# Softmax attention: in each step of the TensorE stream, the filler moves from behind the values to between scores and values

**Profiler page.** The page is one execution under the profiler, slowest core; times in us unless marked ns, Lnnn a source line. Parts: engine busy times, 40 slices in busy tenths (PEclk is TensorE's granted clock), DMA queues, the critical chain, the costliest instruction groups (busy, mean ns, idle before and its releaser), DMA issues.

```text
span 2932.3 us, 69167 instructions; the slowest of 8 cores (2895.1 to 2932.3 us)
## 1 busy us (share of the span) xinstructions
PE 2802.7 (96%) x25922; PEld 1521.7 (52%) x25922; DVE 1009.8 (34%) x1868; ACT 1636.1 (56%) x1905; POOL 1029.6 (35%) x1127
## 2 busy tenths in 40 slices
PE   4999999999999999999999998999999989999999
PEld 3566666666666654444444444554445444444444
DVE  5222225422222223222222214666656522222222
ACT  5999999988888895232222223555445432222222
POOL 5544445544444352122242212233324432232221
PEclk9999999999999999999999999999999999999999
DMA  5131123222222157523563133122115361443210
GB/s 151 31 65 34 45 65 87 60 55 71 49 73 78 47 128 174 159 65 94 107 121 82 58 85 110 58 73 73 66 58 116 62 140 59 104 99 93 68 61 37
DMA packets 106240, 239.21 MB, mean 82 GB/s; under 512 B 21888, under 2 KB 42432, under 8 KB 105920
## 3 DMA queue, kind: packets, MB, share of 16 engines
q1 hardware_dynamic: 77392, 173.65, 18.4%
q0 software_dynamic: 28528, 61.14, 13.4%
HBM read 211.92 MB, written 67.11 MB: 95 GB/s over the span
## 4 chain that ended last, share of the span: by engine, by line
PE 86%; DVE 5%; issue 3%; DMA 2%; ACT 2%; another core or an unknown queue 0%; POOL 0%; SPq 0%; DVEq 0%; ACTq 0%; POOLq 0%
PE wide L1080 15%; PE wide L1058 15%; PE bank L995 10%; PE wide L975 9%; PE wide L1111 8%; PE bank L941 7%; PE wide L1132 6%; PE bank L1235 4%; PE bank L952 4%; PE bank L945 4%; PE bank L1132 1%; ACT e_sb L1598 1%; DVE qsub L1508 1%; PE bank L868 1%; PE wide L868 1%
## 5 line engine op out<-in xcount | busy, mean ns | idle before, releaser
L1598 ACT ACTIVATE e_sb<-wide 128x1024 bf16<-128x1024 f32 x1024 | 973.6, 1034 | 97.9 <-PE wide L975 66.3
L1080 PE MATMUL wide<-h_sb,w2s 128*128 128x512 bf16 x2048 | 455.5, 381 | 2.9 <-ACT rs_sb L1633 2.9
L1058 PE MATMUL wide<-f_xnT,w1s 128*128 128x512 bf16 x2048 | 450.1, 380 | 6.0 <-ACT h_sb L1606 6.0
L1606 ACT ACTIVATE h_sb<-wide,b1f 128x512 bf16<-128x512 f32 x256 | 175.7, 687 | 481.9 <-PE wide L1058 478.6
L995 PE MATMUL bank<-v_h,e_sb 128*128 128x65 bf16 x8192 | 350.1, 194 | 15.9 <-issue 8.6
L995 PEld LDWEIGHTS bank<-v_h,e_sb 128*128 128x128 bf16 x8192 | 287.2, 98 | 127.0 <-issue 126.5
L975 PE MATMUL wide<-q_h,k_h 64*128 64x256 bf16 x4096 | 325.1, 274 | 18.8 <-ACT e_sb L1598 14.4
L1058 PEld LDWEIGHTS wide<-f_xnT,w1s 128*128 128x128 bf16 x2048 | 200.4, 98 | 248.8 <-issue 10.0
L1080 PEld LDWEIGHTS wide<-h_sb,w2s 128*128 128x128 bf16 x2048 | 199.3, 98 | 235.3 <-issue 7.1
L519 POOL TENSOR_TENSOR rt<-rsw,sin_t 128x512 bf16<-128x512 bf16 x128 | 148.0, 1157 | 363.5 <-DMA rsw<-raw 363.5
L1633 ACT ACTIVATE rs_sb<-wide,b2f 128x512 bf16<-128x512 f32 x128 | 87.7, 687 | 323.0 <-PE wide L1080 323.0
(11 more groups left out here) (252 smaller groups left out, 3356.2 us busy)
## 6 DMA issues: line engine op xcount, KB each, us to landing
f_xt<-xs SPq DMA_DIRECT2D x64, 512.0 KB, 4.3
x_res<-xin SPq DMA_DIRECT2D x48, 512.0 KB, 5.0
rsw<-raw SPq DMA_DIRECT2D x512, 32.0 KB, 1.9
xs<-x_res SPq DMA_DIRECT2D x32, 512.0 KB, 3.3
xs<-f_xt SPq DMA_DIRECT2D x32, 512.0 KB, 4.9
b_xt<-xs SPq DMA_DIRECT2D x32, 512.0 KB, 3.3
xs<-b_xt SPq DMA_DIRECT2D x32, 512.0 KB, 2.6
yout<-f_xt SPq DMA_DIRECT2D x32, 512.0 KB, 4.9
```

The lines of the kernel that those rows point to most:

```text
L1058: ins = t.matmul(half[fc % 2], f.w1[s][:, c, fc * 128:(fc + 1) * 128], f.xnT[G % 2][:, c, :], start=(c == 0), stop=(c == NCH - 1))
L1080: ins = t.matmul(half[2 + jc % 2], f.w2[s][fc // 8][:, fc % 8, jc * 128:(jc + 1) * 128], f.h[:, fc, :], start=(fc == 0), stop=(fc == NFC - 1))
L1598: a.activation(e_sb[i % NE][:], wide[i % 3][:].rearrange("p a b -> p (a b)"), AF.Exp, scale=INV_SCALE_A).then_inc(sm["ex"], N("ex", i))
L1606: a.activation(F_[n].h[:, fc, :], half[fc % 2], AF.Gelu, bias=b1f[:, s, fc:fc + 1]).then_inc(sm["hev"], N("hev", (n, G, fc)))
```

**Starting point.**

- time, median of 3 runs: 2930.19 us (2929.74 to 3250.59)
- profiled execution: time 2933.97 us, span 2932.3 us
- spans of the cores: 2895.1 to 2932.3 us
- mean granted clock of TensorE by core: 0.989 to 0.995
- PE busy: 2802.7 us, 96% of the span
- ACT busy: 1636.1 us, 56%
- DVE busy: 1009.8 us, 34%
- ACT exponentials (L1598), 1024: 973.6 us busy, 97.9 us idle ahead of them, 66.3 of it for the scores

**Computes.**

```python
# S = 2048, D = 1024, 16 heads of 64; per core 2 sequences
xn = layernorm(x)
q, k, v = rope(xn @ Wq.T + bq), rope(xn @ Wk.T + bk), xn @ Wv.T + bv
scores = softmax(einsum('bhqd,bhkd->bhqk', q, k) / sqrt(D))
out = einsum('bhqk,bhkd->bhqd', scores, v)
x = x + out @ Wo.T
```

**Modification.** In each step the filler now stands ahead of the values. What is computed, the buffers, the other engines' programs and their order are the same.

```diff
@@ -1025,13 +1025,13 @@
             if 2 * w + 3 < nt:
                 pe_scores(t, 2 * w + 2)
                 pe_scores(t, 2 * w + 3)
-            if w > 0:
-                pe_values(t, 2 * w - 2)
-                pe_values(t, 2 * w - 1)
             if w < nt // 2:
                 unit, lo, hi = fillers(w)
                 if unit:
                     pe_unit(t, unit, lo, hi)
+            if w > 0:
+                pe_values(t, 2 * w - 2)
+                pe_values(t, 2 * w - 1)
```

**Predicted.** The prediction took TensorE, with ScalarE close behind, to bound the attention stage. Its terms, 49 + 22 + 26 + 3 = 100 us of added time, gave 3030 us, range 2980 to 3065.

**Outcome.** Run time went up by 2.9%.

The changed kernel takes 3015.61 us (median; 3011.86 to 3016.69 in three of the four runs) against 2931.86 us before: 84 us more, a ratio of 1.0287 with a 95% interval of 1.0269 to 1.0305.

A forecast was written before the change was run, and what follows sets the result against it.

The forecast's parts named there:

- That only waits could change the time: Attention stage: TensorE's work is only reordered, so the change acts through waits.
- Which wait, and how often: Steps with w % 4 == 0: TensorE's new unit waits for VectorE to empty the filler's bank, 81 times.
- The wait at full size: TensorE's stand before a new filler unit when nothing absorbs it: 1.4 us each.
- The 0.18 us set between normalization and emptying: VectorE's gap between its two works, about 0.18 us of the 2.5 us from values' start to TensorE's release.
- iterations 8 to 13: Attention iterations where nothing absorbs TensorE's wait for the bank: 35 x 1.4 = 49 us.
- That ScalarE would cover a part in iterations 0 to 5: Scores issued ahead of the filler feed ScalarE during the wait, leaving 0.9 us each: 24 x 0.9 = 22 us.
- The other 22 steps: The remaining 22 of the 81 waits for the bank, at about 1.2 us each: 26 us.
- The later release of `e_sb` tiles: Tiles come free a filler (1.0 us) later, so exponentials can start later: some 3 us in all.
- The way to the other side: Early scores feed ScalarE, TensorE catches up in low-filler steps, two thirds of stalls vanish: about 2965 us; within 2%, chance 0.14.

**Why the prediction was right, and where terms of it were off.**

The main cause of the 84 us: in the 81 steps with w % 4 == 0 in which a unit of filler ends, TensorE now finishes the filler first and the values second, while VectorE still takes the values' normalization first and the emptying of the filler's bank second. VectorE stands with a full bank before it until the values are done, and TensorE's next unit, which needs that one bank, waits about 1.0 us. With VectorE's two works exchanged and nothing else, the changed kernel took 2941 us (two runs) for 3016, against 2926 to 2935 of the kernel before on that chip. With the same exchange made to the kernel before, it took 3013 us, a ratio of 1.028: the mismatch turned round, and the same loss.

The Trainium skill, in "PSUM — Partial Sum Buffer", section "Engine vs sequencer instructions", says that the queues of ScalarE, VectorE and GpSimd are strictly first in, first out. This case's trace agrees: in a step whose filler was finished at 1216.46 us, VectorE stayed idle until the values let it start the normalization (L1287) at 1217.07, and emptied the filler's bank only at 1217.69, behind the normalization.

Point by point:

- That only waits could change the time, TensorE's work being the same: right. PE was busy 2801.4 us for 2802.7, and 81 of the 84 us came in the attention stage.
- Which wait, and how often: right. 84 waits of TensorE for an emptied bank, 84.8 us in all, where 81 steps were counted from the plan.
- The wait at full size, forecast 1.4 us: too long, the term that was mis-sized. The trace has 1.09 us. From the start of the values to the next filler the forecast summed 2.5 us; it took 2.22 (1216.30 to 1218.52). The 0.18 us set between normalization and emptying was not there: VectorE began to empty the bank at 1217.69, 0.08 us ahead of the listed end of the normalization. That 0.18 came from a place where VectorE had waited for the filler. So iterations 8 to 13, forecast 35 x 1.4 = 49 us, lost 30.4 us (from the first transposes of iteration 8 to those of iteration 14: 428.5 us before, 458.9 after), 0.87 us a step.
- That ScalarE would cover a part in iterations 0 to 5, 24 x 0.9 = 22 us: this step failed, and the number came near by luck. From the transposes of iteration 0 to the first of iteration 6, over 22 of the 24 steps, the loss was 21.8 us (342.1 us before, 363.9 after), 0.99 us each, practically the whole wait; over the six iterations whole, by the starts of their scores, it was 26.0 us. Little was covered: in 100 us of that stretch ScalarE did 105 exponentials before and 98 after. The two errors, a wait taken too long and a cover that was not there, nearly cancelled. That the values behind the waiting filler held the `e_sb` tile that ScalarE needed next is a small part of the reason: with a sixth tile the six iterations took 395.2 us for 400.9 on core 3. What else kept ScalarE from covering it is not shown.
- The other 22 steps, forecast 1.2 us each, 26 us: 15.5 us in iterations 6 and 7 and 8.7 us from iteration 14 on, together 24.2 us. (By the plan iteration 6 has six of the steps and iteration 8 five, so 34 lie in iterations 8 to 13 and 23 in this group; the 81 stay, and the sum changes by 0.2 us. The stretch measured above, which takes in the first step of iteration 14, has 35.)
- The later release of `e_sb` tiles, forecast some 3 us: probably too small. A sixth tile moved the end of the stage by 9 us, but what it would give the kernel before was not run, so its size stays open. It stayed a side effect, though ScalarE's idle time for it was 150.3 us: with the sixth tile that idle time stood at 145.2 us under another name (waiting for scores), and with VectorE's works exchanged 79.2 us of it cost next to nothing.
- The way to the other side, in which two thirds of the waits vanish because TensorE catches up, did not come about: 84.8 us of waits made the stage 81 us longer. That TensorE had no room to catch up, busy 99.05 of 100 us in iterations 8 to 13 and, with ScalarE at 97.51, 98.32 in the early ones, is read from the trace of the kernel before and not tested.

The forecast was thus 3030 us for 3015.6, 14 us too high: the steps of iterations 8 to 13 were over-priced by 19 us, the rest nearly cancelled. What stays open: an experiment that put the old order back in the 81 steps alone took 2964 to 2973 us and not 2930 to 2945, for it left only 0.54 us of scores between two fillers in one bank; its trace shows 81 waits of that new kind, 38.7 us, but they were not taken away in a run. Of the 10 us that remained with VectorE's works exchanged most may be the transposes', which then waited 8.9 us for the normalization, and a part that of the `e_sb` tiles released later; neither was tested.

**What to carry to other kernels.**

When an in-order engine feeds another, the order of work is a property of the pair: turn it on one, and look at once at which two works the other takes in the old order, and count how often they meet. Between two users of one buffer there must be as much other work as its emptying takes: here 1.0 us of scores and values was enough, and 0.54 us of scores alone left a wait of 0.48 us each time. The Trainium skill, in "Perfetto Trace Analysis", section "Matmuls", advises to rotate independent matmul groups through different PSUM banks, so that the emptying of one overlaps the matmuls of the next; the filler's one bank, and the 84 waits of 1.01 us for it, are what that rule is about, though a second bank was not tried here.

**What the runs showed of the hardware that was not expected.**

ScalarE's largest listed wait was no guide to the cause: 150.3 us for the values became 145.2 us for the scores when a tile was added, with a profiled execution only 11 us shorter (3005.76 for 3016.69 us). And VectorE began its next instruction, on another bank, 0.08 us ahead of the listed end of the one before (1217.69 against 1217.35 + 0.42), while there was a gap of 0.1 us (1217.07 + 0.18 to 1217.35) ahead of an instruction that waits for its predecessor's result.
